# A gated graph network on one core: the opening rebuilt, with TensorE run on the identity, adjacency in banks of its own, aggregation by contraction part, and biases loaded as columns

## The edit

- TensorE runs 28 transposes of the identity before the adjacency's.
- The adjacency's four parts go to banks 4 to 7, so that the aggregation's banks 2 and 3 are not theirs. `BANK_FREE` says which earlier splits each transposed part waits for.
- The first aggregation takes each contraction part `m` for both column blocks, with one weight's transposes in its middle. ScalarE and VectorE split the first state by halves, with adjacency parts between.
- The biases come by strided DMAs from SyncE's queue straight into `bias_cols`, in place of a load as rows from ScalarE's queue, a transpose and a copy.
- VectorE adds epsilon to the variance in place of GpSimd.
- The second graph's statistics move on VectorE to behind the first aggregate's split. The second graph's first features are split in slot (0, 1), ahead of the aggregate's split, in place of the end of slot (0, 0).
- Slots (0, 0) and (0, 1) stand outside the loop, whose body starts with slot 2.

```diff
-        PREP_BANK = [2, 3, 4, 5, 6, 7, 6, 7, 6]
-        EARLY = M + 2
+        PREP_BANK = [4, 5, 6, 7, 4, 6, 7, 6, 7]
+        BANK_FREE = {M: 1, M + 1: 3, M + 2: 4, M + 3: M + 2, M + 4: M + 3}
+        WARMING = 28
...
         def pairs(eng, slot):
-            slot(0, 0, True, False)
+            for j in range(SETS):
+                slot(0, j, True, False)
             with eng.Fori(0, PAIRS - 1) as p:
-                for j in range(1, UNITS):
+                for j in range(SETS, UNITS):
                     slot(p, j, False, False)
-                slot(p + 1, 0, False, False)
-            for j in range(1, UNITS):
+                for j in range(SETS):
+                    slot(p + 1, j, False, False)
+            for j in range(SETS, UNITS):
                 slot(PAIRS - 1, j, False, True)
...
# SyncE
             load_weight("u5", u5_w)
+            for i, b in enumerate(BIASES):
+                sp.dma_start(bias_cols[:, i, :], b.rearrange("(c p) -> p c", p=P),
+                             allow_slow_non_contiguous=True).then_inc(bias_loaded, 16)
...
# GpSimd
-                pool.wait_ge(stats_ready, once(p, s))
-                pool.sem_inc(pool_passed, 1)
-                pool.tensor_scalar(var_eps[:, :], mean_var[s][:, :, 1], EPS, None, ALU.add).then_inc(eps_added, 1)
...
# TensorE, aggregate
+                if first:
+                    for m in range(M):
+                        if m == M // 2:
+                            prepare(M)
+                            pe.wait_ge(first_hi, graph(0, 0))
+                            pe.wait_ge(first_lo, graph(0, 0))
+                        pe.wait_ge(prep_hi, m + 1)
+                        pe.wait_ge(prep_lo, m + 1)
+                        for c in range(C):
+                            done = block(c, m)
+                            if m == M - 1:
+                                done.then_inc(agg_done, 1)
+                    return
...
# TensorE, slot
                 aggregate(p, j, first)
                 if first:
-                    for i in range(EARLY, EARLY + 2):
-                        prepare(i)
-                    pe.wait_ge(bias_loaded, 16 * len(BIASES))
-                    pe.wait_ge(hf0_lo_ready, graph(0, 0))
-                    pe.transpose(turned[0][:, 0:5 * C], bias_rows[:, :],
-                                 ident[0:5 * C, 0:5 * C]).then_inc(bias_turned, 1)
+                    prepare(M + 1)
                 hidden_part(p, j, first)
+                if first:
+                    prepare(M + 2)
+                    prepare(M + 3)
...
# TensorE, ahead of the slots
             pe.wait_ge(ident_ready, 1)
+            for _ in range(WARMING):
+                pe.transpose(turned[0][:, 0:P], ident[:, :], ident[:, :])
             for m in range(M):
                 prepare(m)
             turn_first()
...
# VectorE, slot
+                    if opening:
+                        take_first(0, 1)
...
                     low(a_lo[:, c, :], agg_z[c][:, :], a_hi[:, c, :]).then_inc(a_lo_ready, 1)
                 if first:
-                    for i in range(EARLY, EARLY + 2):
-                        prepare(i)
-                    dve.wait_ge(bias_copied, 1)
+                    statistics(0, 1)
+                    dve.wait_ge(bias_loaded, 16 * len(BIASES))
                     for g, (b0, b1) in enumerate(((1, 0), (2, 0), (3, 4))):
                         dve.tensor_tensor(gate_bias[:, g, :], bias_cols[:, b0, :], bias_cols[:, b1, :],
                                           ALU.add).then_inc(bias_ready, 1)
+                    prepare(M + 2)
+                    prepare(M + 3)
                     normalise(0, 1)
                     turn_first(0, 1, fresh=True)
...
# VectorE, ahead of the slots
-            split_first(0, 0)
-            for m in range(M):
-                prepare(m)
-            take_first_turned()
-            statistics(0, 1)
-            for i in range(M, EARLY):
-                prepare(i)
+            split_half(0, 0, 0)
+            prepare(0)
+            prepare(1)
+            split_half(0, 0, 1)
+            prepare(2)
+            prepare(3)
+            take_first_turned()
+            prepare(M)
+            prepare(M + 1)
```

More of the change, by code:

```diff
@@ L42, in gated_graph_network @@
         wT_lo = {n: sb(f"{n}T_lo", [P, C, D], F32R) for n in w_rows}
-        bias_rows = sb("bias_rows", [5 * C, P])
         bias_cols = sb("bias_cols", [P, 5, C])
@@ L86, in gated_graph_network @@
         ident_zero, ident_ready = sem("ident_zero"), sem("ident_ready")
-        half_ready, rows_summed, bias_turned = sem("half_ready"), sem("rows_summed"), sem("bias_turned")
-        bias_copied, bias_ready = sem("bias_copied"), sem("bias_ready")
+        half_ready, rows_summed = sem("half_ready"), sem("rows_summed")
+        bias_ready = sem("bias_ready")
         prep_turned, prep_hi, prep_lo = sem("prep_turned"), sem("prep_hi"), sem("prep_lo")
@@ L265, in hop_to_features, with slot @@
                                  rows[f]).then_inc(feats_landed, 16)
-            def slot(p, j, first, last):
+            def slot(p, j, opening, last):
+                first = opening and j == 0
                 if first:
@@ L328, in _ @@
             inverse_deviation(0, 0)
-            pool.wait_ge(normed, 2)
+            pool.wait_ge(first_lo, 2)
             sum_halves("w4")
             sum_halves("w3")
+            sum_halves("w5")
             inverse_deviation(0, 1)
-            sum_halves("w5")
             with pool.Fori(0, PAIRS - 1) as p:
@@ L384, in prepare @@
                         pe.wait_ge(w_loaded[name], 16)
-                    if i >= EARLY:
-                        pe.wait_ge(prep_hi, i - 1)
-                        pe.wait_ge(prep_lo, i - 1)
+                    done_with = BANK_FREE[i]
+                    pe.wait_ge(prep_hi, done_with)
+                    pe.wait_ge(prep_lo, done_with)
                     for i_c in range(C):
@@ L402, in aggregate @@
                 s = j % SETS
-                if j < SETS:
+                if first:
+                    pe.wait_ge(first_hi, graph(0, 0, 0))
+                    pe.wait_ge(first_lo, graph(0, 0, 0))
+                elif j < SETS:
                     pe.wait_ge(first_hi, graph(p, s))
@@ L410, in aggregate, with block @@
                     pe.wait_ge(z_summed, unit(*before(p, j)))
+                def block(c, m):
+                    cols = slice(c * P, (c + 1) * P)
+                    return products(agg_z[c], [(hn_hi[s][:, m, cols], hn_lo[s][:, m, cols],
+                                                adjT_hi[:, m, :], adjT_lo[:, m, :])],
+                                    start=m == 0, stop=m == M - 1)
+                if first:
[11 more added lines that the diff above has]
+                    return
                 for c in range(C):
-                    cols = slice(c * P, (c + 1) * P)
                     for m in range(M):
[L414 to L420, removed]
+                        done = block(c, m)
                     done.then_inc(agg_done, 1)
-                    if first and c == 0:
-                        for i in range(M, EARLY):
-                            prepare(i)
             def hidden_part(p, j, first):
@@ L446, in slot @@
                 if first:
-                    for i in range(EARLY, EARLY + 2):
-                        prepare(i)
-                    pe.wait_ge(bias_loaded, 16 * len(BIASES))
-                    pe.wait_ge(hf0_lo_ready, graph(0, 0))
-                    pe.transpose(turned[0][:, 0:5 * C], bias_rows[:, :],
-                                 ident[0:5 * C, 0:5 * C]).then_inc(bias_turned, 1)
+                    prepare(M + 1)
                 hidden_part(p, j, first)
+                if first:
+                    prepare(M + 2)
+                    prepare(M + 3)
                 pe.wait_ge(a_hi_ready, unit(p, j))
                 pe.wait_ge(a_lo_ready, unit(p, j))
-                if first:
-                    pe.wait_ge(prep_hi, EARLY)
-                    pe.wait_ge(prep_lo, EARLY)
                 for c in range(C):
@@ L462, in slot @@
                 if first:
-                    prepare(len(PREP) - 1)
-                    pe.wait_ge(prep_hi, EARLY + 1)
-                    pe.wait_ge(prep_lo, EARLY + 1)
+                    prepare(M + 4)
                 for c in range(C):
@@ L488, in _ @@
             act.activation(warm[:, :], minus_half[:, 0:1], ACT.Sigmoid)
-            for i, b in enumerate(BIASES):
-                act.dma_start(bias_rows[C * i:C * (i + 1), :], b.rearrange("(c p) -> c p", p=P)).then_inc(bias_loaded, 16)
             def copy(dst, src):
@@ L496, in relu, with split_half @@
                 return act.activation(dst, src, ACT.Relu)
+            def split_half(p, s, t):
+                b = parts_of_bank(t)
+                act.wait_ge(normed, graph(p, s, t))
+                relu(hn_hi[s][:, b, :], h_first[s][:, b, :]).then_inc(first_hi, 1)
             def split_first(p, s):
```

(27 more changed lines are left out.)

## The program it belongs to

```python
h = jnp.maximum(_layernorm(x, axis=-1), 0.0)
for _ in range(3):
    a = jnp.einsum('nm,bmd->bnd', adj, h)
    av = jnp.concatenate([a, a], axis=-1)
    z = sigmoid(av @ w3_w.T + w3_b + h @ u3_w.T + u3_b)
    r = sigmoid(av @ w4_w.T + w4_b + h @ u3_w.T + u3_b)
    hv = tanh(av @ w5_w.T + w5_b + (r * h) @ u5_w.T + u5_b)
    h = (1.0 - z) * h + z * hv
return x + h
```

## The kernel as it stood

| | us |
|---|---|
| median of 3 runs | 965.81 |
| lowest and highest | 965.79, 966.36 |
| the profiled execution's own time | 965.75 |
| its span in the profile | 964.0 |
| TensorE busy with products | 952.2 (99%) |
| VectorE busy | 705.2 (73%) |
| ScalarE busy | 491.8 (51%) |

### Profiler output for the unedited kernel

One profiled execution on the slowest core, in us unless ns is written; L12 is line 12 of the kernel. 1 busy time (PEld: TensorE's weight loads), 2 busy tenths in 40 slices (PEclk: granted clock), 3 DMA queues, 4 the chain that ended last, 5 costly groups with the idle time before them and its releaser, 6 DMA issues.

```text
span 964.0 us, 11934 instructions
## 1 busy us (share of the span) xinstructions
PE 952.2 (99%) x4085; PEld 765.8 (79%) x4085; DVE 705.2 (73%) x1227; ACT 491.8 (51%) x813; POOL 30.2 (3%) x42
## 2 busy tenths in 40 slices
PE   7999999999999999999999999999999999999997
PEld 6888888888888888888888888888888888888886
DVE  6677877678676787767877678766887578865765
ACT  4654456444555456444555455444554455545543
POOL 3000000000000000000000010000000000000000
PEclk9999999999999999999999999999999999999999
DMA  5221342213322133232332323323233222331112
GB/s 218 88 88 44 110 153 87 87 55 119 131 87 87 69 127 109 87 109 69 105 122 73 124 72 100 127 78 109 87 109 125 74 84 87 126 119 60 45 44 87
DMA packets 54162, 93.53 MB, mean 97 GB/s; under 512 B 5882, under 2 KB 39172, under 8 KB 54020
## 3 DMA queue, kind: packets, MB, share of 16 engines
q1 hardware_dynamic: 54128, 93.35, 28.6%
q10 hardware_dynamic: 20, 0.01, 0.0%
HBM read 44.05 MB, written 40.89 MB: 88 GB/s over the span
## 4 chain that ended last, share of the span: by engine, by line
PE 99%; DMA 1%; DVE 0%; ACT 0%; issue 0%; SPq 0%; DVEq 0%
PE bank L345 98%; DMA adj_rows<-in_adj 1%; PE bank L379 0%; PE bank L391 0%; PE bank L358 0%; DVE h_last L677 0%; DVE cand L675 0%; DVE x_out L683 0%; ACT cand L590 0%; PE bank L366 0%; SPq L215 0%; PE bank L451 0%; DVEq L674 0%
## 5 line engine op out<-in xcount | busy, mean ns | idle before, releaser
L734 DVE TENSOR_TENSOR rh<-r_buf,hf 128x512 f32<-128x512 f32 x96 | 66.1, 689 | 142.6 <-ACT r_buf L553 141.8
L345 PE MATMUL bank<-adjT_hi,hn_hi 128*128 128x512 f32 x384 | 152.7, 398 | 0.0
L345 PE MATMUL bank<-adjT_lo,hn_hi 128*128 128x512 f32 x384 | 152.2, 396 | 0.0
L345 PE MATMUL bank<-adjT_hi,hn_lo 128*128 128x512 f32 x384 | 152.1, 396 | 0.0
L578 ACT ACTIVATE cand<-bank,gate_bias 128x512 f32<-128x512 f32 x94 | 64.5, 688 | 111.6 <-PE bank L345 111.6
L493 ACT ACTIVATE a_hi<-bank 128x512 fp32r<-128x512 f32 x96 | 56.9, 593 | 119.0 <-PE bank L345 119.0
L601 DVE TENSOR_TENSOR a_lo<-bank,a_hi 128x512 fp32r<-128x512 f32 x96 | 65.7, 685 | 55.3 <-ACT a_hi L493 55.3
L553 ACT ACTIVATE r_buf<-bank,gate_bias 128x512 f32<-128x512 f32 x96 | 66.1, 689 | 72.7 <-PE bank L345 72.7
L493 ACT ACTIVATE u_kept<-bank 128x512 f32<-128x512 f32 x96 | 57.4, 597 | 77.7 <-PE bank L345 77.7
L690 DVE TENSOR_TENSOR cand<-z_buf,cand 128x512 f32<-128x512 f32 x94 | 63.0, 671 | 34.3 <-ACT cand L578 32.8
L345 PEld LDWEIGHTS bank<-adjT_hi,hn_hi 128*128 128x128 f32 x384 | 72.4, 189 | 17.9 <-issue 0.3
(11 more groups left out here) (88 smaller groups left out, 1853.9 us busy)
## 6 DMA issues: line engine op xcount, KB each, us to landing
h_bounce<-h_blocks SPq DMA_DIRECT2D x47, 512.0 KB, 2.6
h_nodes<-h_bounce SPq DMA_DIRECT2D x188, 128.0 KB, 3.0
x_in<-in_x SPq DMA_DIRECT2D x16, 512.0 KB, 4.4
x_out<-x_in SPq DMA_DIRECT2D x16, 512.0 KB, 2.9
f_bounce<-f_blocks SPq DMA_DIRECT2D x15, 512.0 KB, 2.6
f_feats<-f_bounce SPq DMA_DIRECT2D x60, 128.0 KB, 3.0
out<-x_out SPq DMA_DIRECT2D x14, 512.0 KB, 2.8
w_rows<-in_L_gnn_w_w SPq DMA_DIRECT2D x3, 512.0 KB, 8.4
```

Source lines behind the costliest of these rows:

```text
L345: last = pe.matmul(dst[:, :], w, m, start=start and i == 0, stop=stop and i == len(passes) - 1, skip_group_check=onto)
L734: dve.tensor_tensor(rh[:, c, :], r_buf[:, c, :], hf[s][:, c, :], ALU.mult).then_inc(rh_ready, 1)
```

## On the chip

About level: a run takes 0.29% less time than it did.

The kernel after takes 963.06 us (median of 8 runs, 962.91 to 963.24) against 965.88 us before in the same runs: a ratio of 0.9971, 95% interval 0.9961 to 0.9980. The gain is 2.82 us, and the time lies just under the forecast range of 963.2 to 966.2 us. The profiled execution took 963.18 us, with a span of 961.4 us.

A forecast was written before the change was run, and what follows sets the result against it. TensorE was taken to set the end, nearly without a gap from about 12.2 us, so only the opening could pay while no other engine fell behind. 965.8 - 0.9 gave 964.9 us, range 963.2 to 966.2 us.

The forecast's parts named there:

- the turned opening would cost about half once warm: TensorE's opening: 16 adjacency transposes (3.66 us) and 8 of the first state (1.71 us) should cost about half when warmed.
- VectorE would then set the start, near 10.6 us: Start of aggregation: VectorE finishes half the first low part and one adjacency block from about 8.7 us on.
- the first slot would run 2.5 us ahead: First slot: with the biases' transpose gone, it runs about 2.5 us ahead of the kernel before.
- VectorE would idle some 2 us waiting for the turned w4: VectorE in the opening: idles some 2 us for the turned w4, then has an unbroken queue.
- TensorE would wait 1.3 us for VectorE's queue behind it: Second graph's split, now behind its statistics: TensorE waits some 1.3 us, about 0.5 us of it ahead of the aggregation.
- 0.9 us of gain: Gain left at the second graph's u3 products after TensorE's wait; subtracted from 965.8 us.
- 39.7 us: Time near which VectorE was to end the second graph's split, its work being the same.
- 38.4: Time in us at which TensorE was to want the second graph's split.
- a half of a low part costs 1.19 us: VectorE's first low part: one half priced as half of 2.37 us.
- VectorE's queue is the next limit behind the start: After the wait for w4, VectorE's unbroken queue makes TensorE wait at the second graph's split.
- the loop would add nothing: Behind the second graph's split TensorE is again the limit, and the loop's slots hold the same work.
- The way to the other side: Bias columns landing 4 us after VectorE asks, near 26 us, shift the queue: about 968.5 us; slower overall given 0.07.

## Review

### Why the prediction was wrong

The main cause of the 2.82 us: the first product of the first aggregation starts at 10.28 us in place of 12.12 us, and TensorE, which does not wait for another engine again until its last transposes, carries this through. The rest is 0.3 us by which the first 12 products run faster and 0.6 us in the rest of the opening: w5's transposes no longer wait for GpSimd's sum, the biases' transpose is gone, and products follow closer. The early start needs both of two chains shortened. TensorE's opening transposes cost 0.13 to 0.14 in place of 0.23 us each once 28 transposes of the identity had run; with these left out of the kernel after, it takes 964.42 us. And VectorE's split of the first adjacency part ends at 10.14 us, since only one half of the first state now stands ahead of it and the other no longer meets GpSimd's sum. The warm-up alone in the kernel before took 966.37 us, and 965.85 us with TensorE kept at work: no gain at all, as VectorE still released the first product 2.0 us after TensorE had ended its transposes. The 0.6 us is read from the two traces; no run took the biases' loads or w5's place back alone.

Point by point:

- That the turned opening would cost about half once warm: right, 0.6 and 0.54 of it. 16 adjacency transposes took 2.19 in place of 3.66 us, 8 of the first state 1.04 in place of 1.91 us.
- That VectorE would then set the start, near 10.6 us: right in mechanism, 0.3 us too late. I took half of a pair's 2.37 us, 1.19 us, for a half. The pair was one half of 0.69 us and one of 1.72 us, which stood behind a GpSimd sum. Alone each takes 0.69 us.
- That the first slot would run 2.5 us ahead: 2.77 us at the second graph's u3 products (37.79 against 40.56 us).
- That VectorE would idle some 2 us waiting for the turned w4, and then have an unbroken queue: right, 2.6 us, and no wait behind it up to 37.6 us.
- That TensorE would wait 1.3 us for VectorE's queue behind it, so that 0.9 us of gain was left: wrong, and this is the step that failed. I had VectorE end the second graph's low part at 39.7 us; it ended near 37.6 us, just ahead of TensorE's need at 37.8 us, TensorE did not wait, and 2.8 us were left. The mis-sized term is the length of VectorE's queue behind the turned w4. I took only 0.4 us off the 40.09 us at which the kernel before ended the same work. But from 17.29 us to there VectorE had waited 4.60 us (1.29, 3.06 and 0.25), and behind the change it does not wait. Taking the waits out, and adding 2.03 us for the second graph's statistics and 0.38 us for a start at 17.67 us, gives 37.9 us, an estimate from the two traces and within 0.4 us of what was measured.
- That a half of a low part costs 1.19 us explains a part of these 2.1 us at most. For the second graph's pair, 1.28 us in both traces (at 31.92 us before), it is 1.1 us, if I priced them so. The first graph's pair stands ahead of VectorE's wait of 2.6 us for the turned w4, so its error reaches the queue only through the start, by 0.3 us. How the other 0.7 us came about stays open.
- The sum itself did not close: 2.5 us ahead less a wait of 1.3 us is 1.2 us, not 0.9, and 40.56 less 2.5 puts TensorE's need at 38.1 us, not 38.4. The 0.9 us is 40.56 less 39.7 and rests on the 39.7 alone.
- That VectorE's queue is the next limit behind the start: right, but it does not bind in the kernel after. With 1.28 us of VectorE work added in the first slot, the second graph's u3 products began 1.02 us later and the kernel took 964.24 us, 1.2 us more.
- That the loop would add nothing: right, 929.46 us from the end of the opening to the last product in both.
- The way to the other side, bias columns that land late: it did not come. VectorE added the biases at 21.51 us with no wait for the load. No run made them late, so the 968.5 us is untested.

What stays open: how the time of the kernel without the warm-up splits. Its executions lie from 964.01 to 965.08 us and only the slowest has a trace. How my 39.7 us was made up is open in part too, as said above.

The Trainium skill, TensorE: Matmul & The Clock Gate, section "What's actually happening", has the clock at 1.2 or 2.4 GHz by how busy the engine was. The traces agree in one execution directly: after 2.02 us without work the granted clock read 0.50 from 13 to 16 us, and products started 0.43 us apart in place of 0.23.

### What to carry to other kernels

Ahead of pricing an operation from a group's sum, ask for its shortest and longest duration: a pair of 2.37 us was 0.69 and 1.72 us, and the difference was another engine's. Ahead of carrying the end of a queue from one trace to a changed kernel, take out the waits in it: here 4.6 us of VectorE's 22.8 us before, which the change removed. Warming TensorE paid here only once the chain that releases its first real product was as short as its own, and where the warmed engine then waited 2 us, three of ten executions took about 1.5 us more, the traced one with its first products at half pace. Where several chains end within a microsecond of one another, as here TensorE's transposes, VectorE's split and GpSimd's w5 sum, undo them one by one to see which the gain hangs on.

### What the runs showed of the hardware

- GpSimd's sum and VectorE's operation, each with two operands in SBUF, took turns: 1.72 us in place of 0.69 us for VectorE when the sum was ahead, and 1.81 in place of about 1.27 us for the sum when VectorE was. A VectorE operation with one operand in PSUM kept 0.68 us beside the same sum.
- A granted clock of 1.00 in the record doesn't prove full pace early in a program: before, it read 1.00 from 6.80 to 12.19 us while transposes started 0.23 us apart, twice the 0.11 us of those after 15 us.
- The same 28 transposes of the identity took from 4.62 to 6.07 us in nine profiled executions, so the moment at which the pace rises is not fixed. Even at 6.07 us the first product started at 10.23 us: the start has room for that.
- In the profiled execution after, the granted clock had fallen to 0.50 at the very end, and the last two transposes took 0.70 us in place of 0.45 us, which gives 0.25 us of the gain back.
